# Loading and splitting the expert weights in nine pieces of three experts, in place of three whole tensors

**Profile.** The page is one execution under the profiler, slowest core; times in us unless marked ns, Lnnn a source line. Parts: engine busy times, 40 slices in busy tenths (PEclk is TensorE's granted clock), DMA queues, the critical chain, the costliest instruction groups (busy, mean ns, idle before and its releaser), DMA issues.

```text
span 120.8 us, 4253 instructions; the slowest of 8 cores (115.2 to 120.8 us)
## 1 busy us (share of the span) xinstructions
PE 100.1 (83%) x1378; PEld 80.9 (67%) x1378; DVE 84.3 (70%) x238; ACT 67.4 (56%) x236; POOL 50.0 (41%) x57
## 2 busy tenths in 40 slices
PE   5799688969689819999997999973995899999930
PEld 5576567959455517767764668963984799999810
DVE  5283989898759002578575645777888779999962
ACT  4112366979738006199877143882644685866740
POOL 7100000000033019999700089982543656674810
PEclk9999999999999985999999999999999999999997
DMA  2752662389934996175364133780000000000101
GB/s 65 159 37 42 165 155 62 92 193 233 356 78 137 289 341 203 44 190 59 25 201 189 14 137 87 194 68 0 8 0 3 8 0 0 0 5 3 49 3 43
DMA packets 17766, 11.90 MB, mean 98 GB/s; under 512 B 11216, under 2 KB 16720, under 8 KB 17104
## 3 DMA queue, kind: packets, MB, share of 16 engines
q1 hardware_dynamic: 17312, 8.08, 29.4%
q0 software_dynamic: 432, 3.54, 8.8%
HBM read 8.76 MB, written 2.85 MB: 96 GB/s over the span
## 4 chain that ended last, share of the span: by engine, by line
PE 59%; DVE 14%; issue 12%; DMA 7%; SPq 3%; ACT 2%; DVEq 1%; ACTq 0%
PE TB L735 7%; PE S L751 4%; PE S L712 4%; PE TB L771 3%; PE S L771 3%; PE S L701 3%; DMA wkv<-in_Wkv 3%; PE S L918 2%; PE S L714 2%; PE S L921 2%; PE S L920 2%; PE TB L894 2%; PE TB L896 2%; PE TB L895 2%; DMA y2d<-z 2%
## 5 line engine op out<-in xcount | busy, mean ns | idle before, releaser
L611 POOL TENSOR_TENSOR quads<-qbd,quads 128x256 f16<-128x256 f32 x36 | 23.9, 674 | 14.5 <-ACT quads L1049 14.3
L966 ACT ACTIVATE prob<-S,nmax 128x256 f32<-128x256 f32 (+15 forms) x64 | 23.5, 386 | 10.3 <-DVE nmax L1119 9.9
L1119 DVE TENSOR_REDUCE nmax<-S 128x2 f32<-128x512 f32 (+15 forms) x32 | 13.6, 434 | 11.8 <-PE S L717 11.8
L1049 ACT ACTIVATE quads<-qbd 128x256 f16<-128x256 f32 x36 | 14.9, 414 | 10.7 <-DVE qbd L1256 10.2
L735 PE MATMUL TB<-ident,prob 128*128 128x128 f32 x96 | 15.2, 281 | 1.4 <-ACT prob L966 1.2
L583 POOL DMA_DIRECT2D w<-in_Wup x2 | 1.2, 616 | 31.8 <-DMA evw<-in_evrows 31.8
L966 ACT ACTIVATION_READ_ACCUMULATOR prob<-S,nmax 128x1 f32 x64 | 13.8, 216 | 0.0
L918 PE MATMUL S<-wdnh,quads 128*128 128x128 f16 x64 | 11.6, 219 | 1.6 <-DVE qbd L1271 1.5
L894 PE MATMUL TB<-xTh,wuph 128*128 128x256 f16 x44 | 12.0, 273 | 0.0
L896 PE MATMUL TB<-xTh,wupl 128*128 128x256 f16 x44 | 12.0, 272 | 0.0
L895 PE MATMUL TB<-xTl,wuph 128*128 128x256 f16 x44 | 12.0, 272 | 0.0
(11 more groups left out here) (152 smaller groups left out, 272.8 us busy)
## 6 DMA issues: line engine op xcount, KB each, us to landing
w<-in_Wup POOLq DMA_DIRECT2D x2, 1152.0 KB, 10.4
w<-in_Wdn POOLq DMA_DIRECT2D x1, 1152.0 KB, 6.9
q2rep<-qd SPq DMA_DIRECT2D x1, 1024.0 KB, 8.9
evw<-in_evrows SPq DMA_DIRECT2D x1, 1024.0 KB, 11.7
y1d<-z SPq DMA_DIRECT2D x2, 512.0 KB, 6.4
y2d<-z SPq DMA_DIRECT2D x8, 128.0 KB, 2.2
q2rep<-qd SPq DMA_DIRECT2D x1, 512.0 KB, 5.3
quads<-q_by_channel SPq DMA_DIRECT2D x4, 64.0 KB, 2.9
```

Of the source, the lines that this page charges most:

```text
L611: nc.gpsimd.tensor_tensor(hidl[n % KEPT][:, :], hid[n % HELD][:, :], hidh[n % KEPT][:, :], ALU.subtract).then_inc(lo_done, 1)
L966: last = nc.scalar.activation(prob[:, PB[g]:PB[g] + W2], bank(o, n)[:, 256 * a:256 * a + W2], ACT.Exp, bias=nmax[:, g:g + 1], accum_out=su ...
L1049: nc.scalar.activation(hidh[n % KEPT][:, :], hid[n % HELD][:, :], ACT.Copy).then_inc(hi_done, 1)
L1119: nc.vector.tensor_reduce(nmax[:, 2 * j:2 * j + 2], bank(o, n)[:, :].rearrange("p (a w) -> p a w", a=2)[:, :, 0:W2], AX.X, ALU.max, negate ...
```

**Starting point.**

| what | value |
|---|---|
| time, median of 3 runs | 123.26 us (122.93 to 126.45) |
| the profiled execution: own time / span of the slowest core | 122.39 us / 120.8 us |
| spans of cores 0 to 7 | 117.8, 118.7, 119.0, 116.2, 116.9, 120.8, 118.8, 115.2 us |
| busy on core 5 | PE 83%, DVE 70%, ACT 56%, POOL 41% |
| longest piece of the chain put down to "issue" between 32 and 62 us | core 2: 3.18 us (at 40.45); core 3: 1.28 (at 39.30); core 4: 0.99 (at 40.49); core 0: 1.14 (at 32.76); core 7: none over 0.8 |
| loads of w (1152 KB each), issue to landing | in_Wup 10.4 us (median of 2), in_Wdn 6.9 us |
| idle of GpSimd ahead of the first split | 7.5 us, on the load of w |

**Reference program.**

```python
qkv = x @ Wattn + battn                      # 16 heads of 8 channels
att = softmax(causal(q k^T * scale + q . embk[t - s]))
y = att v + att . embv[t - s]
x = layernorm(x + y @ Wproj + bproj)

def expert(x, Wg, Wu, Wd):                   # 128 -> 256 -> 128
    return silu(x @ Wg.T) * (x @ Wu.T) @ Wd.T
out = expert(x, Wg_s, Wu_s, Wd_s)            # shared
for e in range(8):                           # cw: the two best sigmoid scores, else 0
    out = out + cw[..., e:e+1] * expert(x, Wg[e], Wu[e], Wd[e])
x = layernorm(x + out)
```

**Modification.** The float32 staging tile keeps its size but is cut into six slots of three experts (384 KB each). The nine pieces come in the order gates 0-2, ups 0-2, gates 3-5, ups 3-5, gates 6-8, ups 6-8, then the downs of 0-2, 3-5 and 6-8. Each load waits until the one before it has landed. After the split of a piece the load of the next but one is issued. The loads of the down pieces no longer wait for the attention output of sequence 0; they wait for the slot and for the load before. The third down piece is split between the second and third call of low. TensorE waits before experts 0, 3 and 6 for the pieces of those experts alone, and the same for the down products.

```diff
@@ -127,6 +127,10 @@
     SUMS = E1 * CH
     RANK = 5
 
+
+    THIRDS = 3
+    THIRD = E1 // THIRDS
+
     LAG, KEPT = 4, 10
 
     HELD = 5
@@ -177,7 +181,7 @@
         gt, eq = (ahead[:, :, :, i, :] for i in range(2))
         rank = sb("rank", [P, CH, E], F32)
         weight = [sb(f"weight{c}", [P, CH, E1], F32) for c in range(B)]
-        w32 = sb("w32", [P, 2, E1 * I], F32)
+        w32 = sb("w32", [P, 2 * THIRDS, THIRD * I], F32)
         wr32 = sb("wr32", [P, E], F32)
 
         first_in = sb("first_in", [P, T + C + 2], F32)
@@ -278,7 +282,7 @@
         ek_in = sem("ek_in")
         ev_in = sem("ev_in")
         wp_in = sem("wp_in")
-        w32_in = [sem(f"w32_in{i}") for i in range(3)]
+        w32_in = [sem(f"w32_in{i}") for i in range(3 * THIRDS)]
         router_in = sem("router_in")
 
         warm_ready = sem("warm_ready")
@@ -569,42 +573,57 @@
                 nc.gpsimd.tensor_tensor(xpb[n][:, :, :], xb[n][:, :, :],
                                         bp_bc[:, :].unsqueeze(1).broadcast_to([P, 2, C]), ALU.add).then_inc(xpb_done, 1)
 
-            def split_weights(i, hi, lo):
-
+            def third_of(w, i):
+
+                mine = w[:, THIRD * i:THIRD * i + THIRD]
+                return mine.rearrange("p e c -> p (e c)") if len(w.shape) == 3 else mine.rearrange("p e a c -> p (e a c)")
+
+            def weights(i, gates_and_ups, downs):
+
+                if i < 2 * THIRDS:
+                    return third_of(gates_and_ups[:, i % 2, :, :], i // 2)
+                return third_of(downs, i - 2 * THIRDS)
+
+            def load_weights(i):
+
+                if i:
+                    pool.wait_ge(w32_in[i - 1], 16)
+                if i >= 2 * THIRDS:
+                    pool.wait_ge(w_lo_done, i - 2 * THIRDS + 1)
+                pool.dma_start(w32[:, i % (2 * THIRDS), :], weights(i, Wup, Wdn)).then_inc(w32_in[i], 16)
+
+            def split_weights(i):
+
+                hi, lo = weights(i, wuph, wdnh), weights(i, wupl, wdnl)
+                whole = w32[:, i % (2 * THIRDS), :]
                 pool.wait_ge(w32_in[i], 16)
-                nc.gpsimd.tensor_copy(hi, w32[:, i % 2, :]).then_inc(w_hi_done, 1)
+                nc.gpsimd.tensor_copy(hi, whole).then_inc(w_hi_done, 1)
                 pool.wait_ge(w_hi_done, i + 1)
-                nc.gpsimd.tensor_tensor(lo, w32[:, i % 2, :], hi, ALU.subtract).then_inc(w_lo_done, 1)
-
-            def load_weights(i, src):
-
-                if i >= 2:
-                    pool.wait_ge(w_lo_done, i - 1)
-                pool.dma_start(w32[:, i % 2, :], src).then_inc(w32_in[i], 16)
+                nc.gpsimd.tensor_tensor(lo, whole, hi, ALU.subtract).then_inc(w_lo_done, 1)
 
             pool.wait_ge(k_spread_in, 4 * 16)
             pool.wait_ge(q2rep_in[1], 16)
             pool.wait_ge(ev_in, 16)
-            for w in range(2):
-                load_weights(w, Wup[:, w, :, :].rearrange("p e i -> p (e i)"))
+            load_weights(0)
             pool.wait_ge(bp_in, 16)
             residual(0)
+            load_weights(1)
             pool.wait_ge(q2_done, 2 + len(PIECES))
-            split_weights(0, wuph[:, 0, :, :].rearrange("p e i -> p (e i)"),
-                          wupl[:, 0, :, :].rearrange("p e i -> p (e i)"))
-            pool.wait_ge(router_in, 3 * 16)
-            nc.gpsimd.tensor_copy(wrh[:, :], wr32[:, :]).then_inc(wr_done, 1)
-            residual(1)
-            pool.wait_ge(wr_done, 1)
-            nc.gpsimd.tensor_tensor(wrl[:, :], wr32[:, :], wrh[:, :], ALU.subtract).then_inc(wr_done, 1)
-            split_weights(1, wuph[:, 1, :, :].rearrange("p e i -> p (e i)"),
-                          wupl[:, 1, :, :].rearrange("p e i -> p (e i)"))
-
-            pool.wait_ge(y2_back[0], 4 * 16)
-            load_weights(2, Wdn.rearrange("p e a c -> p (e a c)"))
+            for i in range(2 * THIRDS):
+                split_weights(i)
+                if i + 2 < 2 * THIRDS:
+                    load_weights(i + 2)
+                if i == 2 * THIRDS - 2:
+                    pool.wait_ge(router_in, 3 * 16)
+                    nc.gpsimd.tensor_copy(wrh[:, :], wr32[:, :]).then_inc(wr_done, 1)
+                    residual(1)
+                    pool.wait_ge(wr_done, 1)
+                    nc.gpsimd.tensor_tensor(wrl[:, :], wr32[:, :], wrh[:, :], ALU.subtract).then_inc(wr_done, 1)
+            for i in range(2 * THIRDS, 3 * THIRDS):
+                load_weights(i)
             pool.wait_ge(x1_done, 2)
-            split_weights(2, wdnh[:, :, :, :].rearrange("p e a c -> p (e a c)"),
-                          wdnl[:, :, :, :].rearrange("p e a c -> p (e a c)"))
+            split_weights(2 * THIRDS)
+            split_weights(2 * THIRDS + 1)
 
             def low(n):
                 pool.wait_ge(hi_done, n + 1)
@@ -613,6 +632,8 @@
 
             for n in range(B * UNITS):
                 low(n)
+                if n == 1:
+                    split_weights(2 * THIRDS + 2)
 
         @block.tensor
         def _(pe):
@@ -888,6 +909,8 @@
 
                     y_out_wait(pe, 1, n - len(TB) + 2)
                 xh, xl = xTh[:, c * TOK:c * TOK + TOK], xTl[:, c * TOK:c * TOK + TOK]
+                if c == 0 and half == 0 and e % THIRD == 0:
+                    pe.wait_ge(w_lo_done, 2 * (e // THIRD + 1))
                 for w in range(2):
                     b = GU[n % HELD][:, w * TOK:w * TOK + TOK]
                     wh, wl = (t[:, w, e, P * half:P * half + P] for t in (wuph, wupl))
@@ -906,8 +929,8 @@
                 else:
                     y_out_wait(pe, 1, n)
 
-                pe.wait_ge(w_lo_done, 3)
                 e = n % E1
+                pe.wait_ge(w_lo_done, 2 * THIRDS + e // THIRD + 1)
                 for half in range(2):
 
                     pe.wait_ge(hi_done, 2 * n + half + 1)
@@ -923,7 +946,6 @@
                 end.then_inc(down_ready, 1)
 
 
-            pe.wait_ge(w_lo_done, 2)
             for c in range(B):
                 for e in range(E1):
                     n = c * E1 + e
```

**Forecast.** TensorE, busy 83% of the span, was taken to set the end, so its standstills count. Closing the holes leaves cores 0, 1 and 6 last: 3.0 us off 123.3 gives 120.3 us, range 118.3 to 122.9.

**Effect.** The kernel now needs 4.7% more time.

| | before | after |
|---|---|---|
| time, median | 123.09 us (122.27 to 126.45, 4 runs) | 128.53 us (127.9 to 129.37, 4 runs) |
| ratio after / before | | 1.047 (95%: 1.036 to 1.058) |
| span of the slowest core in the profile | 120.8 us (core 5) | 126.4 us (core 6) |
| spans of all cores | 115.2 to 120.8 us | 122.5 to 126.4 us |
| first low part, median of 8 cores | 73.2 us | 80.3 us |

The kernel is 4.7% slower. In some executions the cores of one half of the chip run slower, whatever the kernel; the medians here are over all runs, the ratios and their intervals over the undisturbed ones.

What follows compares the result with a forecast made beforehand.

Steps and rivals of the forecast that it cites:

- Step 1: Relative products on TensorE: the 3.18 us hole on cores 5 and 2, read as held-up instruction supply, should mostly go.
- Step 2: Whole span: cores 5 and 2 regain their holes, cores 0, 1 and 6 set the end, 117.8 against 120.8 us.
- Step 3: GpSimd's third split: two thirds end 2.2 us sooner; third low part about 1 us later, absorbed by VectorE's wait.
- Step 4: Down loads: they land before 70 us in a chain of single pieces.
- The way to the slower side, 126 us,: Fetches and sequence 0's output meet spread traffic, late third split delays hidden units: 1.3 us each; slower had chance 0.06.

**Why the prediction was wrong.**

The forecast was 120.3 us, a gain by the hole in TensorE that the whole weight loads leave, with GpSimd's side neutral. It came out at 128.5, against 123.1 for the kernel before.

**The main cause.** The changed kernel lets each load wait for the one before it, and this wait stands in GpSimd's own program, ahead of the splits and of the low parts of the hidden units. The gate and up pieces, 384 KB and about 4 us each, are chained too, so the down loads begin at 63 to 67 us on the 8 cores instead of 53 to 60. The down loads come next in GpSimd's program. On the slowest core GpSimd stood 3.4 and 6.2 us at the two waits for down pieces, and the first down split began at 75.1 us (median of the cores) instead of 66.4. With the waits between the down pieces alone taken away the kernel took 123.53 us instead of 128.53; with the gates' and ups' taken away too, 122.02, where the kernel before took 122.42. So about 5.0 of the 6.1 us come from the chain of the down pieces where it is started late. With the same chain put on the kernel before, where it begins at 55 to 60 us, the time was 123.12 us, not told apart from 122.42. The chain of the gates and ups, which delays the start, has most of the rest by the medians, though the 122.02 us come from four runs and have no interval.

**Step 1: the hole closes, because instruction supply is no longer held up. Right, as far as the traces show.** In the kernel before, TensorE stood still in the middle of a run of like matmuls (the relative products), waiting for nothing that the profile names, for 1.0 to 3.2 us on six of the eight cores and 0.7 on a seventh. With the loads in pieces this hole is gone on all cores. It was there in both kernels that load gates and ups whole (with only the down tensor in pieces it stood on all eight cores, 1.3 to 4.0 us), and in none of the four with pieces, chained or not. Whether the size of one load or the 2.3 MB queued at once matters was not separated.

The kept traces bear out that TensorE lacked instructions. In the kernel before, between 41 and 45 us on the slowest core, the weights' queue took 92.3% of the DMA engines' time, and one packet of 0.02 MB went through an instruction queue:

```profile
q0 software_dynamic: 151, 1.24, 92.3%
q8 instruction: 1, 0.02, 2.6%
```

By the trace's packet records it holds 16384 bytes and ran from 41.79 to 43.44 us; TensorE resumed at 44.88. On all fourteen cores with a hole of 1.0 us or more, in the two kernels with whole loads, TensorE stopped ahead of the same matmul, its 431st, and resumed 1.3 to 1.5 us after such a packet had ended. On the 32 cores of the four kernels with pieces that packet had ended 1.5 to 4.6 us before the same matmul, and nothing stopped. No run held up such a packet by itself.

The Trainium skill, "Runtime: NRT & Kernel Launch", section "Instruction fetch mechanics", says that each engine's instruction memory is refilled in blocks of 16 KiB over a DMA queue. The packets of 16384 bytes agree with it.

**Step 2: the size of the gain, 3.0 us. Too large, and given back at once.** The sum gave the hole back to the two cores with the longest one and let the others, taken to have small holes at most, set the end. Over the stage that holds the hole, the cores gained 1.65 us (22.17 to 20.52 us, median); two of those others had holes of 1.3 and 1.5 us too. And the next two stages, up to the first projection and from there to the first expert, lost 1.57 and 1.55 us: on the slowest core GpSimd now splits the last gates and ups at 59 to 65 us, just when VectorE prepares the first projection, where it was idle before. VectorE's multiplication with rden went from 0.43 to 1.67 us beside a GpSimd subtraction, TensorE stood from 59.1 to 62.0 us, and the granted clock was 0.56 and 0.59 in the four us after. Without any chain these two stages took 1.54 and 8.95 us instead of 2.61 and 10.50. Even so, with the hole closed and no chain, the kernel took 122.02 us against 122.42: no gain of 3 us is there.

The Trainium skill, "SBUF — State Buffer", section "Who interferes with whom", says that VectorE and GpSimd share a pair of SBUF ports under an exclusive lock, held for the whole instruction, and that a VectorE operation with two SBUF inputs contends for it with a GpSimd operation that reads SBUF. The trace agrees: the multiplication started at 60.20 us beside a subtraction of 59.96 to 61.59 us and ended at 61.87, 0.28 us after it.

**Step 3: GpSimd's side is neutral. This is the step that failed.** It said that two thirds of the third split, that of the down tensor, "end 2.2 us sooner". That took for granted that this split starts when the layer norm is done, as before. The lengths were nearly right: two thirds of the split take 5.2 us (76.50 to 81.70) where the whole took 6.8, so 1.6 us less. But the start moved by 8.7 us (66.4 to 75.1), since GpSimd was standing at a wait for a piece. A wait of VectorE for the transfer of sequence 1's output, 0.87 us that ended at 82 us, was to absorb a late low part; the first low part came 7.1 us later (73.2 to 80.3). On the slowest core TensorE waited 3.7 us for it ahead of the first down product. From the first expert matmul to the first down product the cores took 10.19 us instead of 6.06 (median); with the two waits between down pieces taken away, 6.06 again.

The stretch behind the first down product took 1.5 us more (16.75 instead of 15.25), and on the slowest core the granted clock was 0.50 there from 84 to 92 us. That this follows from the chain of the down pieces isn't shown: without that chain it still took 16.70 us, without any chain 15.93. Its cause stays open.

**Step 4: the down loads land before 70 us. Wrong.** The prediction gave no sum for it. On the slowest core they were issued at 65.3, 69.3 and 76.0 us; the second took 6.2 us, beside the 512 KB spill of y1 that started at 68.8. The third had not been issued when the layer norm was done, at 68.1.

**The way to the slower side, 126 us,** named more contention and the late third split. The late third split is not the cause: with that split done ahead of all low parts the kernel took 130.04 us, no less than 128.53; and with the down half of the change put on the kernel before, that late split included, it took 123.12 us (1.004 of before, 0.998 to 1.010). The right rival, an engine's own program blocked by the wait that paces its loads, was not on the list.

**What to carry to other kernels.**

A wait that paces DMA is paid by the engine in whose program it stands: it holds up everything written behind it. Before loads are cut into chained pieces on an engine that also computes, add up the landings (here nine of about 4 us after 33 us, by which estimate the last lands near 70 us even if nothing else delays it) and compare the sum with the moment when that engine is next needed. Pieces without the chain closed the same hole in TensorE and left GpSimd free. A gain read from a hole is worth only what the later stages don't take back: here the stage with the hole gained 1.65 us, and the time without any chain was 122.02 against 122.42 us.

**What was not expected of the hardware.**

A VectorE operation on two SBUF tensors of 128x256 went from 0.43 to 1.67 us beside a GpSimd subtraction of 1.63 us, and one of the rank's comparisons (also two inputs in SBUF) from 0.42 to 1.53 beside another one:

```profile
77.75 1.53 DVE L1306 TENSOR_TENSOR ahead<-gate 128x128 f32<-128x128 f32 x1
```

A pause of TensorE can cost again behind it, by the granted clock. The 2.90 us pause ahead of the first projection (59.12 to 62.02 us) was followed by a granted clock of 0.56 and 0.59, while after the 0.70 us that the kernel before paused at the same place (63.60 to 64.30 us) it stayed at 1.00. The price can be read from the same 32 content products, after on core 6 and before on core 5:

```profile
62.95 3.24 PE L772 MATMUL S<-pt,v 128*32 128x256 f32 x32
64.91 1.93 PE L751 MATMUL S<-pt,v 128*32 128x256 f32 x32
```

That is 1.3 us more, and the four projection matmuls ahead of them took 0.99 instead of 0.68 us. The length of the pause doesn't decide it alone: in the kernel before, a pause of 2.58 us on core 2, ahead of the second projection, was followed by 0.72 and 0.50, and one of 2.73 us on core 3 by 1.00.

TensorE can run out of instructions under queued loads. With 2.3 MB of weights queued, it stood up to 4.0 us in a straight run of matmuls until 1.3 to 1.5 us after a packet of 16384 bytes had come through an instruction queue, and with pieces of 384 KB it never stopped there.
